# Retrieval stage: the transfers of a pile issued set by set, in the order in which their sources are made

## The edit

The 32 transfers of a pile keep their sources, their destinations and their sizes. Their order is now by source: the eight of the marks, then eight each of the high, the middle and the low part. The sync queue waits ahead of each eight for their own source only, where it had waited for the low part and the marks ahead of all. In the order of the sync queue's program a pile now stands at the chunk after the turn and not at the sixth after it, and so ahead of stores that fall between the two.

```diff
--- before.py
+++ after.py
@@ -913,14 +913,14 @@
                 def pile(k):
                     g, h = jobs[k]
                     N, b = width(k), k % 2
-                    sp.wait_ge(lo_made, k + 1)
-                    sp.wait_ge(marks_copied, 2 * first_tile[g + 1])
                     if k >= 2:
                         sp.wait_ge(x_made, CHUNKS * (k - 1))
-                    for s in range(2):
-                        for u in range(4):
-                            lo = s * KEYS + 16 * u
-                            for j in range(4):
+                    for j, (source, value) in ((3, (marks_copied, 2 * first_tile[g + 1])), (0, (hi_made, k + 1)),
+                                               (1, (mid_made, k + 1)), (2, (lo_made, k + 1))):
+                        sp.wait_ge(source, value)
+                        for s in range(2):
+                            for u in range(4):
+                                lo = s * KEYS + 16 * u
                                 of = parts[lo:lo + 16, b, j, 0:N] if j < 3 else marks[lo:lo + 16, g % 2, h, 0:N]
                                 at_row = s * KEYS + 16 * j
                                 slots = range(16)[4 * u:4 * u + 4] if s == 0 else range(16)[u::4]
@@ -951,7 +951,7 @@
                         store(k - 1)
                         if k + 1 < len(jobs):
                             load(k + 1)
-                    if k + 1 < len(jobs) and c == turn_at(k) + 6:
+                    if k + 1 < len(jobs) and c == turn_at(k) + 1:
                         pile(k + 1)
                     if n - DRAWN_AFTER in draw_at:
                         store_drawn(draw_at[n - DRAWN_AFTER])
```

## The program it belongs to

```python
def _pk(x, Wq_pk, pk_keys):
    q = (x @ Wq_pk).reshape(b, n, P, HEADS, DIM_KEY).transpose(2, 0, 1, 3, 4)
    sim = jnp.einsum('pbnhd,pkhd->pbnhk', q, pk_keys)
    scores, idx = jax.lax.top_k(sim, PK_TOPK)
    idx0 = idx[0]
    idx1 = idx[1] * NUM_KEYS
    index = (idx0[..., :, None] + idx1[..., None, :]).reshape(b, n, HEADS, PK_TOPK * PK_TOPK)
    score = (scores[0][..., :, None] + scores[1][..., None, :]).reshape(b, n, HEADS, PK_TOPK * PK_TOPK)
    final_scores, pk_idx = jax.lax.top_k(score, FINAL_TOPK)
    final_indices = jnp.take_along_axis(index, pk_idx, axis=-1)
    final_scores = jax.nn.softmax(final_scores, axis=-1)
    return (final_scores, final_indices)
...
kv_scores, indices = _pk(x, Wq_pk, pk_keys)
...
k = jnp.einsum('bnhk,bnhkd->bnhd', kv_scores, keys_table[ind])
v = jnp.einsum('bnhk,bnhkd->bnhd', kv_scores, values_table[ind])
```

## Baseline

| | us |
|---|---|
| median of 3 runs | 3969.8 (3969.04 to 3976.51) |
| the profiled execution's own time | 3980.28 |
| its span | 3978.4 |
| PE busy | 3164.2 (80%) |
| DVE busy | 2544.7 (64%) |
| ACT busy | 1359.5 (34%) |
| POOL busy | 1219.8 (31%) |
| mean granted clock of TensorE | 0.882 |

### One profiled run, no edit

The page is one execution under the profiler, slowest core; times in us unless marked ns, Lnnn a source line. Parts: engine busy times, 40 slices in busy tenths (PEclk is TensorE's granted clock), DMA queues, the critical chain, the costliest instruction groups (busy, mean ns, idle before and its releaser), DMA issues. The chain is left out here.

```text
span 3978.4 us, 51578 instructions
## 1 busy us (share of the span) xinstructions
PE 3164.2 (80%) x15392; PEld 1929.8 (49%) x15392; DVE 2544.7 (64%) x7294; ACT 1359.5 (34%) x2967; POOL 1219.8 (31%) x1221
## 2 busy tenths in 40 slices
PE   5447769997998998998999878768794743999787
PEld 4335655554554554444555554534573531444363
DVE  3588959987886887454666512265444457999812
ACT  2224444554554455543322210042333224000033
POOL 1077763664664566201000002040000001454400
PEclk8668979999999999999999878978896666999879
DMA  0123334434444344540000100000000004000000
GB/s 8 59 54 89 115 98 107 113 103 95 129 105 107 93 119 102 115 93 24 25 25 22 66 23 0 12 7 4 15 0 2 0 3 106 0 0 0 0 7 6
DMA packets 132981, 204.20 MB, mean 51 GB/s; under 512 B 41614, under 2 KB 101719, under 8 KB 129307
## 3 DMA queue, kind: packets, MB, share of 16 engines
q1 hardware_dynamic: 105115, 144.92, 14.6%
q0 software_dynamic: 27648, 56.68, 5.3%
HBM read 140.86 MB, written 10.03 MB: 38 GB/s over the span
## 5 line engine op out<-in xcount | busy, mean ns | idle before, releaser
L978 POOL DMA_INDIRECT pk_drawn<-in_rows,pk_row_of x864 | 877.5, 1016 | 603.3 <-PE psum L1034 302.5
L1059 PE MATMUL psum<-pk_W,pk_kv 128*128 128x512 f32 (+1 forms) x1600 | 766.0, 561 | 4.4 <-issue 4.3
L1389 DVE SCALAR_TENSOR_TENSOR pk_W<-psum,pk_E 128x512 f32<-128x512 f32 (+1 forms) x800 | 505.8, 632 | 334.5 <-ACT pk_E L1209 319.3
L1209 ACT ACTIVATE pk_E<-psum 128x512 f32<-128x512 f32 (+1 forms) x800 | 442.0, 553 | 742.5 <-PE psum L1049 733.2
L3000 PE MATMUL psum<-tree_w,tree_x 128*128 128x512 bf16 x1728 | 384.5, 381 | 112.1 <-PEq L120 90.7
L1048 PE MATMUL psum<-pk_stack,pk_spread 128*128 128x512 bf16 (+1 forms) x800 | 294.3, 368 | 200.9 <-DVE pk_W L1389 122.7
L1059 PEld LDWEIGHTS psum<-pk_W,pk_kv 128*128 128x128 f32 x1600 | 298.9, 195 | 105.7 <-issue 11.7
L3000 PEld LDWEIGHTS psum<-tree_w,tree_x 128*128 (+1 forms) x1728 | 168.5, 99 | 314.5 <-issue 124.4
L3071 DVE COPY_PREDICATED leaf_acc<-leaf_path,psum 128x512 f32<-128x512 uint32 x468 | 310.9, 728 | 6.2 <-PE psum L3000 3.3
L1049 PE MATMUL psum<-pk_stack,pk_spread 128*128 128x512 bf16 (+1 forms) x800 | 292.3, 365 | 0.0
L1034 PEld LDWEIGHTS psum<-ident,pk_drawn 128*128 128x128 f32 x1728 | 240.6, 204 | 91.8 <-issue 84.6
(11 more groups left out here) (576 smaller groups left out, 5369.9 us busy)
## 6 DMA issues: line engine op xcount, KB each, us to landing
pk_kv<-in_kv SPq DMA_DIRECT2D x25, 2048.0 KB, 9.2
pk_stack<-pk_parts SPq DMA_DIRECT2D x480, 64.0 KB
pk_drawn<-in_rows,pk_row_of POOLq DMA_INDIRECT x864
pk_stack<-pk_marks SPq DMA_DIRECT2D x160, 64.0 KB
peer_soft_kv<-peer_kept SPq DMA_DIRECT2D x32, 288.0 KB, 2.7
tree_weights_x<-in_tree_w SPq DMA_DIRECT2D x32, 256.0 KB, 4.5
peer_kept<-pk_made SPq DMA_DIRECT2D x20, 256.0 KB, 2.1
pk_stack<-pk_parts SPq DMA_DIRECT2D x120, 32.0 KB
```

The lines of the kernel that those rows point to most:

```text
L978: nc.gpsimd.indirect_dma_start(drawn[:, m % 2, r, :], None, I["rows"][:, :], bass.IndirectOffsetOnAxis(ap=row_of[:, t % 2, j, r:r + 1], ax ...
L1059: nc.tensor.matmul(ps[:, 4, 0:N], kv[:, k % 2, c, :], W[:, n % 3, 0:N], start=(c == 0), stop=(c == CHUNKS - 1)).then_inc(acc_done, 1)
L1209: nc.scalar.activation(E[:, n % 2, 0:width(k)], ps[:, 2 + n % 2, 0:width(k)], ACT.Exp).then_inc(e_made, 1)
L1389: nc.vector.scalar_tensor_tensor(W[:, n % 3, 0:width(k)], ps[:, n % 2, 0:width(k)], TOP + 0.5, E[:, n % 2, 0:width(k)], ALU.is_gt, ALU.mul ...
```

## Timing with the edit

Change in run time: -1.1%.

| | before | after |
|---|---|---|
| median, us | 3973.16 (4 runs) | 3935.18 (3922.17 to 3936.41, 4 runs) |
| ratio to before | | 0.9894 (95% interval 0.9871 to 0.9917) |
| the profiled execution's own time, us | 3980.28 | 3936.25 |
| its span, us | 3978.4 | 3934.4 |
| PE's five waits for a pile, us | 73.0 | 25.0 |

The kernel became faster by 1.06%, some 42 us by the ratio (the medians lie 38 us apart). In a later set of runs the ratio was 0.986 (0.9839 to 0.9881), some 56 us (the medians lie 52 us apart); single runs of that set lay between 3908.02 and 3936.29 us, so both medians are within the kernel's own spread.

The account below looks back on a forecast made before the run. In the lockstep retrieval stage, PE's waits for piles, bound by sync-queue issues, count fully as kernel time. Cuts of 47 us (four waits), 5 (first pile) and 8 (clock) make 60: 3969.8 - 60 = 3910 us, range 3896 to 3932.

Parts of the forecast that it names:

- What bounds the wait: Where the token group changes: 32 sync-queue issues of 0.65 us behind the low part hold PE, not the transfers; 13.47 us once.
- 11.8 us off each of four waits: At the four group changes: early issue moves the pile's last landing from 925.3 to about 913.5, 47 us in all.
- The first pile, 5 us: PE's wait at the first pile: its parts come almost together, so only the marks' set, 5 us, is gained.
- The clock, 2 us at each of four changes: After waits of 1 or 2 us, PE's granted clock mostly no longer falls to 0.50: 2 us each, 8 in all.
- The slower outcome: Marks' sets sharing DMA engines delay every pile or gather by over 3 us in 25 jobs: about 3985 us; chance 0.02.

## Review

### Why the prediction was right in its mechanism and too large in its sum

**What bounds the wait: right.** PE starts a job when its pile, 32 small transfers from four sources (the marks, and the high, middle and low parts of the logits), has landed. The prediction said that where the token group changes, what holds PE is the sync queue's 32 issues of 0.65 us each, all behind the low part, and not the transfers themselves. With the same transfers in the new order but all behind the low part and the marks, the kernel kept its waits (76.3 us in five; 73.0 before) and took 3983 us, a ratio of 1.0024 (1.0009 to 1.0039); with each eight behind its own producer the waits were 25.0 us and the ratio 0.9894 (0.9871 to 0.9917), and 0.986 (0.9839 to 0.9881) in a later set. That is the main cause of the outcome: the queue now issues the marks and the high and middle parts while the later parts are still being made. The marks alone ahead gave 0.9958, the parts alone as they are made 0.9953; moving the pile in the queue's program alone gave 1.0013 (0.9997 to 1.0029), no change. Whether the early issues need that new place was not tried.

**"11.8 us off each of four waits": right at three, wrong at the first.** The three later changes of group lost 10.7, 12.4 and 12.2 us (35.3, forecast 35.4). The first lost 7.4 (19.44 to 12.02). The spacing of the parts was read at one change and used for all four. At the first, the jobs are 256 columns wide and the chunks shorter; the high part is ready at 574.3 and the low one at 578.0, 3.6 us apart where the others have 7.3. The 24 part issues take 15.7 us from the high part on, whatever the low part does:

```profile
568.07 5.11 SPq L927 DMA_DIRECT2D pk_stack<-pk_marks  x8
...
573.75 0.59 ACT L1155 ACTIVATE pk_parts<-psum 128x512 bf16<-128x512 f32 x1
...
574.36 15.72 SPq L927 DMA_DIRECT2D pk_stack<-pk_parts  x24
...
577.24 0.73 DVE L1371 TENSOR_TENSOR pk_parts<-pk_left,pk_parts 128x512 bf16<-128x512 f32 x1
```

(Timeline of the changed kernel.) PE was back by 593.9, up to 3.8 us after the last issue ended, where the prediction took 2.0. This step was too large by 4.4 us.

**"The first pile, 5 us": the wait shrank, the time did not.** PE's first wait went from 12.3 to 7.0 us as said. But the prediction took every microsecond of PE's waiting for one of the kernel's, and in the jobs of the first group the traces speak against that: there the waits for gathers grew by as much. With the early first pile ACT waited 10.3 to 11.0 us for gathers between 270 and 400 us, in three profiles; with the late one 5.2 to 6.7 us, in five. The first four jobs took 261.3 to 262.2 us with it and 258.5 to 262.0 without. The changed kernel with only its first pile held back took 3931 us, beside 3926 for the changed kernel, with overlapping intervals (0.986 to 0.9899; 0.9839 to 0.9881), and its first four jobs were no longer (262.0 us). By these traces the step gave nothing and was 5 us too large; that the gathers are what takes it up is an inference from the waits, and the times alone could not show a matter of 5 us.

**The clock, 2 us at each of four changes: right at three, its total met partly by luck.** The prediction expected that after short waits PE's clock would no longer fall. The granted clock over the three later jobs went from 0.91 to 1.00, full speed (2.4 GHz), and they lost 5.9 us beyond their waits, for the 6 forecast. At the first change the wait was still 12 us and the clock still fell, so by its own reason this step gives nothing there. That job all the same lost 2.5 us beyond its wait, 2.0 of them ahead of it, from a cause that is not shown; so the total of 8.4 us looks like the 8 forecast. At the changes of group, after waits of 6.9 us and more the first matmul took 0.61 us, at the lower level (1.2 GHz), and after waits of 3.4 us and less 0.39 us. The Trainium skill's page "TensorE: Matmul & The Clock Gate", section "Part 1: The HAM clock gate", says that an idle PE falls to 1.2 GHz and comes back after sustained work; these rows agree.

**The sum.** The forecast of 60 us, less 4.4 for the first change, 5 for the first pile and 2 for the clock, is 48.6 us; with the 2.5 us that no step foresaw it is the 51.1 us measured at the changes. The other 21 jobs took 2.9 us more. The two comparisons of times, some 42 and 56 us, lie around it. The first median, 3935.2 us, is 25 us above the forecast and 3 us above its range; its ratio, taken from the 3969.8 us of before, is 3927.7 us. The range allowed too little for the kernel's own spread: ten runs of the changed kernel lay between 3908 and 3936 us, and the first high part came at 273.7 us in one profile and at 286.3 in another, with granted clocks of 0.67 and 0.55 between 100 and 200 us, in stages whose code is the same.

**The slower outcome did not come.** The prediction allowed for the marks' transfers, now issued at once behind each 2 MB load of the table, delaying piles or gathers in all 25 jobs. They did follow each load at once, yet no pile beyond the five held PE up, and the 21 jobs with no change of group took 1263.0 and 1259.9 us in two profiles, in place of 1260.1.

### What to carry to other kernels

When a consumer waits for a batch of small transfers, look at the issuing queue's own track: if it is solid from the last producer to the release, count the issues behind that producer, and put ahead of it what other producers have ready. Work the spacing of the producers out at every place where the wait occurs, since jobs of another width give another gain. Look also at the second-longest wait before counting a saved microsecond in full; a wait near it swallows the first few.

### What the runs showed of the hardware that I had not expected

- The same 32 transfers, grouped by source, landed later at some places. With all issues behind the low part, PE resumed 1.8, 2.6, 4.1 and 4.9 us after the last issue ended at the four changes of group, beside 2.0, 2.0, 2.5 and 2.5 us with the sources in turn; the five waits were 3.3 us longer and the kernel 0.24% slower (1.0009 to 1.0039). The sync queue's packets, the same in number and bytes, took 14.6% and 14.7% of the engines' span in two kernels with the old order, 15.2% in this one and 16.4% in the changed one. Why was not tried. The Trainium skill's page "DMA: Bandwidth & Descriptors", section "Anatomy of one DMA — SWDGE (gpsimd) path", puts about 2 us of fixed cost, mostly the confirmation of the last write, on a transfer that GpSimd issues. These the sync queue issues; the 2.0 to 2.5 us lie near that figure, the 4.1 and 4.9 us above it.
- The sync queue was held 0.60 us, by the median, by one 64 KB transfer of 16 rows with four copies of each, but for as little as 0.32 us by a 64 KB store of 128 rows, and 0.43 us by a 2 MB load of the table.
- Single jobs with no wait for a pile differed by 3.2 us between runs, with a granted clock of 0.95 in place of 1.00. Which jobs these were changed from profile to profile, though not at random: the second job of 512 columns took 63.9 us in the profile of the kernel before and in the first one of the changed kernel, and 67.1 us in the six others. The twelve jobs of 512 columns that make all the rest of the second to fourth groups took 776 to 784 us in the eight profiles: a spread that hides a single early pile.
